# Modulation rows made before the first transposes, with unread matmuls ahead of them, and both parts of the attention weights made by VectorE

**Profile.** How to read it: one execution, slowest core, us unless ns; L and a number is a source line. 1 busy time by engine, 2 the same in 40 slices (tenths; PEclk the granted TensorE clock), 3 DMA queues, 4 the chain that set the end, 5 groups by cost and what they waited for, 6 DMA issues and landing times.

```text
span 808.5 us, 13357 instructions
## 1 busy us (share of the span) xinstructions
PE 777.2 (96%) x4481; PEld 662.9 (82%) x4481; DVE 456.6 (56%) x1096; ACT 323.5 (40%) x532; POOL 309.0 (38%) x318
## 2 busy tenths in 40 slices
PE   5999999998899999999999999999999999999995
PEld 3778878876687989898988989898988889898985
DVE  4767889878764455535553743564365446434341
ACT  3454445535353254415443532453263344423240
POOL 2222566557735233143415143413315052243323
PEclk9999999999999999999999999999999999999998
DMA  9501222225665236143723443453337132232212
GB/s 357 191 31 47 101 99 99 100 99 180 224 202 146 53 84 170 52 89 71 198 54 58 139 90 75 92 166 79 54 95 192 30 51 46 35 62 53 48 33 24
DMA packets 44682, 82.25 MB, mean 102 GB/s; under 512 B 5778, under 2 KB 28634, under 8 KB 44354
## 3 DMA queue, kind: packets, MB, share of 16 engines
q0 software_dynamic: 16576, 26.30, 17.0%
q1 hardware_dynamic: 21124, 36.20, 13.5%
q10 hardware_dynamic: 6912, 18.88, 7.8%
HBM read 55.65 MB, written 26.10 MB: 101 GB/s over the span
## 4 chain that ended last, share of the span: by engine, by line
PE 78%; DVE 8%; issue 4%; POOL 4%; DMA 2%; ACT 1%; DVEq 0%; ACTq 0%; POOLq 0%
PE ps L624 41%; PE ps L636 20%; PE ps L513 4%; POOL xg L1279 3%; PE ps L661 2%; PE ps L607 2%; PE ps L565 2%; PE ps L503 1%; DVE st L902 1%; PE ps L677 1%; DMA gbr<-gbscr,meta 1%; PE ps L485 1%; PE ps L557 1%; DVE X L1070 1%; DMA meta<-xg 1%
## 5 line engine op out<-in xcount | busy, mean ns | idle before, releaser
L1340 POOL DMA_INDIRECT out<-ysb,rowid x67 | 106.9, 1595 | 312.4 <-DVE ysb L1200 275.7
L624 PE MATMUL ps<-xhi,whi 128*128 128x512 f32 x512 | 161.2, 396 | 1.1 <-DVE hf L1183 1.1
L624 PE MATMUL ps<-xhi,wlo 128*128 128x512 f32 x512 | 161.1, 395 | 0.0
L624 PE MATMUL ps<-xlo,whi 128*128 128x512 f32 x512 | 160.8, 395 | 0.2 <-DVE xlo L1152 0.2
L845 ACT ACTIVATE sg<-ps 128x512 f32<-128x512 f32 x128 | 76.5, 598 | 207.6 <-PE ps L624 204.2
L1183 DVE TENSOR_TENSOR hf<-ps,sg 128x512 f32<-128x512 f32 x128 | 88.5, 692 | 117.3 <-ACT sg L845 117.3
L636 PE MATMUL ps<-whi,hhi 128*128 128x256 f32 x512 | 144.7, 283 | 0.0
L636 PE MATMUL ps<-wlo,hhi 128*128 128x256 f32 x512 | 143.5, 280 | 0.0
L636 PE MATMUL ps<-whi,hlo 128*128 128x256 f32 x512 | 143.5, 280 | 0.0
L1172 DVE TENSOR_TENSOR hlo<-hf,hhi 128x512 fp32r<-128x512 f32 x128 | 88.5, 691 | 69.8 <-ACT hhi L824 69.8
L624 PEld LDWEIGHTS ps<-xlo,whi 128*128 128x128 f32 x512 | 96.0, 188 | 24.2 <-DVE xlo L1152 0.6
(11 more groups left out here) (183 smaller groups left out, 925.8 us busy)
## 6 DMA issues: line engine op xcount, KB each, us to landing
raw<-we ACTq DMA_DIRECT2D x48, 384.0 KB, 4.3
rows<-xg SPq DMA_DIRECT2D x20, 512.0 KB, 3.9
raw<-we SPq DMA_DIRECT2D x16, 384.0 KB, 5.1
xg<-padt SPq DMA_DIRECT2D x8, 532.0 KB, 6.5
out<-X SPq DMA_DIRECT2D x8, 512.0 KB, 4.5
modb<-modscr SPq DMA_DIRECT2D x8, 384.0 KB, 4.0
X<-x SPq DMA_DIRECT2D x1, 2560.0 KB, 18.0
X<-x SPq DMA_DIRECT2D x3, 512.0 KB, 11.4
```

Of the source, the lines that this page charges most:

```text
L624: mm = pe.matmul(ps[f % 2 * 2 + n_][:, :], a[:, at:at + P], b_[:, k, :], start=(k == 0 and a is hi and b_ is xhi), stop=(k == KH - 1 and b ...
L1340: pool.indirect_dma_start(out, bass.IndirectOffsetOnAxis(ap=rowid[:, t:t + 1], axis=0), ysb[:, t, :], None, bounds_check=B * S - 1, oob_is ...
```

**Starting point.**

| what | value |
|---|---|
| median of 3 runs | 809.87 us (809.66 to 810.18) |
| the profiled execution's own time | 810.25 us |
| its span in the profile | 808.5 us |
| TensorE busy | 777.2 us, 96% of the span |
| VectorE, ScalarE, GpSimd busy | 456.6, 323.5, 309.0 us |
| chain that ended last, by engine | PE 78%, DVE 8%, issue 4%, POOL 4%, DMA 2%, ACT 1% |
| issue of the loads `A1` (attention weights) and `M2` (modulation) | at 2.27 and 2.74 us |
| first product for `modc` | at 5.62 us |
| transposes of batch 0, and of batch 1 | 12.44 us for 1.94 us, and 29.57 us for 1.04 us |
| `wql` on VectorE (128x1536, difference of two tiles) | 13.80 us for 1.76 us |

**Computes.**

```python
mod = (silu(c) @ wmod).reshape(8, 6, 1, 256)          # c is 8 x 256, wmod 256 x 1536
sa, ca, ga, sb, cb, gb = (mod[:, n] for n in range(6))
ga = (2 * (ga >= 0) - 1) * maximum(abs(ga), 0.25)     # gb likewise
h = layernorm(x) * (1 + ca) + sa
x = x + ga * attention(h, Wqkv, ...)                  # (q k^T) v without softmax, group norm, out projection
h = layernorm(x) * (1 + cb) + sb
x = x + gb * experts(h, gate_w, w1, w2, w3)           # top 2 of 8, routed
```

**Change tried.** The load `M2` is issued ahead of `A1`. TensorE starts with six matmuls of zeros that nobody reads, makes `modc`, runs eight more unread matmuls, and makes the modulation rows there, ahead of the transposes of batch 0. ScalarE copies the rows out of PSUM into `modp` after the `hTh` and `hT` of batch 0; VectorE reads `modp`, and its `modulation_rows()` now stands after the `bd` of step -1 rather than after the `first_stats(1)`. The high part `wqh` is made by VectorE and not by ScalarE, and TensorE waits for `wqh` and `wql` separately. ScalarE's `first_norm(1)` stands behind its `qT`.

```diff
+        modp = h2[1][0:B, :, :].rearrange("p a b -> p (a b)")[:, 0:4 * D].rearrange("p (n d) -> p n d", n=2)
...
+            sp.dma_start(M2[:, :], modb_in).then_inc(mr_ld, 16)
             sp.dma_start(A1[:, :], attp).then_inc(a_ld, 16)
-            sp.dma_start(M2[:, :], modb_in).then_inc(mr_ld, 16)
...
         def _(pe):
+            def warm(n):
+                for _ in range(n):
+                    pe.matmul(ps[0][:, :], gao[:, 0, 0:P], gao[:, 0:2, :].rearrange("p b d -> p (b d)"), start=True, stop=True)
+            pe.wait_ge(gao_z, 1)
+            warm(6)
             pe.wait_ge(mc_ld, 16)
             pe.wait_ge(mc_sil, 3)
...
             mm.then_inc(mc_ps, 1)
+            warm(8)
+            pe.wait_ge(mr_ld, 16)
+            for n, ch in enumerate((2, 4, 3, 5)):
+                for k in range(KH):
+                    mm = pe.matmul(ps[2 + n // 2][0:B, n % 2 * D:(n % 2 + 1) * D], sT[:, k, :],
+                                   wmodb[:, k, (ch - 2) * D:(ch - 1) * D], start=(k == 0), stop=(k == KH - 1))
+            mm.then_inc(mc_ps, 1)
             pe.wait_ge(c_ld, 16)
-            pe.wait_ge(a_ld, 16)
...
                 if isinstance(i, int) and i == -1:
-                    pe.wait_ge(mr_ld, 16)
-                    for n, ch in enumerate((2, 4, 3, 5)):
-                        for k in range(KH):
-                            mm = pe.matmul(ps[2 + n // 2][0:B, n % 2 * D:(n % 2 + 1) * D], sT[:, k, :],
-                                           wmodb[:, k, (ch - 2) * D:(ch - 1) * D], start=(k == 0), stop=(k == KH - 1))
-                    mm.then_inc(mc_ps, 1)
+                    pe.wait_ge(a_ld, 16)
                     pe.wait_ge(ini, 1)
-                    pe.wait_ge(wq_l, 1)
+                    pe.wait_ge(wq_h, 1)
...
                     queries(0, wqh, hTh, hT_r)
+                    if isinstance(i, int) and i == -1:
+                        pe.wait_ge(wq_l, 1)
                     queries(1, wql, hTh, None)
...
             first_norm(0)
-            act.wait_ge(a_ld, 16)
-            act.activation(wqh[:, :, :], wqkv, ACT.Copy).then_inc(wq_h, 1)
...
-                if not cur and nx2:
-                    first_norm(i + 2)
+                if isinstance(i, int) and i == -1:
+                    act.wait_ge(mc_ps, 2)
+                    for n in range(2):
+                        act.activation(modp[:, n, :], ps[2 + n][0:B, :], ACT.Copy).then_inc(mr_cp, 1)
+                    act.wait_ge(a_ld, 16)
                 if nxt:
...
+                if not cur and nx2:
+                    first_norm(i + 2)
...
             dve.wait_ge(a_ld, 16)
+            dve.tensor_copy(wqh[:, :, :], wqkv).then_inc(wq_h, 1)
             dve.wait_ge(wq_h, 1)
...
             def modulation_rows():
-                dve.wait_ge(mc_ps, 2)
-                g2 = (ps[2][0:B, 0:D], ps[3][0:B, D:2 * D])
+                dve.wait_ge(mr_cp, 2)
+                g2 = (modp[:, 0, 0:D], modp[:, 1, D:2 * D])
...
                     first_stats(i + 2)
-                    modulation_rows()
...
                 dve.tensor_tensor(bd[:, :, :].rearrange("p a b -> p (a b)"), ps[6][:, 0:KH * P], c("mask"), ALU.mult)\
                    .then_inc(bd_r, 1)
+                if isinstance(i, int) and i == -1:
+                    modulation_rows()
```

More of the change, by code:

```diff
@@ L238, in adaln_moe_kernel @@
         raw_ld = [sem(f"raw_ld{n}") for n in range(2)]
+        mr_cp = sem("mr_cp")
         mc_exp, mc_sil, mc_ps, mc_v, mc_st, mb_ld = (sem(n) for n in ("mc_exp", "mc_sil", "mc_ps", "mc_v", "mc_st", "mb_ld"))
@@ L483, in step @@
                     wait(pe, x1_r, i * 2)
+                    if isinstance(i, int) and i == 0:
+                        pe.wait_ge(mr_cp, 2)
                     for h in range(KH):
@@ L951, in modulation_rows @@
                 dve.tensor_tensor(modr[:, 4, :], modt[:, 1, 0, :], modt[:, 1, 1, :], ALU.mult)
-                dve.tensor_scalar(modr[:, 1, :], ps[2][0:B, D:2 * D], 1.0, None, ALU.add).then_inc(mc_v, 1)
-                dve.tensor_copy(modr[:, 2, :], ps[3][0:B, 0:D]).then_inc(mc_v, 1)
+                dve.tensor_scalar(modr[:, 1, :], modp[:, 0, D:2 * D], 1.0, None, ALU.add).then_inc(mc_v, 1)
+                dve.tensor_copy(modr[:, 2, :], modp[:, 1, 0:D]).then_inc(mc_v, 1)
                 dve.wait_ge(mc_v, 9)
```

**Estimate beforehand.** TensorE was taken to bound step -1, with VectorE and TensorE nearly level in step 0. VectorE's added 4.4 us less 3.3 us gained leaves 1.1 us: 809.9 + 1.1 = 811.0 us, range 809.5 to 812.9 us.

**Outcome.** About level: a run takes 0.48% more time than it did.

The changed kernel takes 813.74 us (median of 15 runs, 809.85 to 817.28) against 809.84 us before (15 runs, 809.18 to 810.81): 1.0048 times the time, 95% interval 1.0032 to 1.0064. So it is slower by 3.9 us, and its runs spread over 7.4 us where those before spread over 1.6 us. The profiled execution took 812.49 us, 1.25 us under the median.

A forecast was written before the change was run, and what follows sets the result against it.

The forecast's parts named there:

- The cost: VectorE's modulation rows, now between bd and the first statistics of step 0: estimated 4.4 us reading SBUF.
- the gain is given back: At step 0's first statistics: 4.4 us of rows against 3.3 us gained, so 1.1 us later, with TensorE waiting.
- the gain: Step -1 on TensorE: rows leave the gap before batch 0's queries, so queries and bd come 3.3 us earlier.
- The other forecast: The whole kernel's time if VectorE's new place for the modulation rows cost nothing: 806.6 us.
- the way to a clearly slower end: Opening: TensorE stays at the slow cadence, the sixteen matmuls take 6.8 us, all moves 3.3 us more, 814.3 us.

The follow-up runs named there:

- the second trace of the changed kernel: The changed kernel run once more with nothing edited, for another trace of it: 815.19 us (one run).

**Why the prediction was wrong.**

The main cause of the slowdown is the new place of VectorE's modulation rows: behind `bd` (the masked product of keys and values, VectorE's last work of step -1 for TensorE) they stand in front of VectorE's statistics and low parts of step 0, for which TensorE then waits 2.2 and 0.8 us. With the same VectorE instructions put instead between VectorE's four additions to the keys and values of step -1, the kernel took 809.37 us, 4.4 us less than the changed kernel's 813.74 us; with 4.0 us of statistics that nobody reads put behind `bd` in the kernel before, that one took 814.36 us, 4.4 us more than its 809.93 us.

The prediction had this mechanism, and forecast 811.0 us (809.5 to 812.9) from 4.4 us of VectorE work against 3.3 us gained on TensorE. Point by point:

- The cost was right. The rows took VectorE 4.35 us (29.08 to 33.43 us) where 4.4 us were estimated. Each single-source instruction on 8x256 took 0.27 us from SBUF, 0.40 us from PSUM before. The Trainium skill's "VectorE: DVE Perf Modes", section "Why PSUM operands drop a tier", says that fp32 from PSUM is capped at the plain rate; these numbers agree in their direction.
- That the gain is given back was right: TensorE's averages of step 0, which wait for VectorE's statistics, came 2.97 us late, and that shift reached the experts unchanged.
- The step that failed is the gain. It was to be 3.3 us at `bd` and measured 1.03 us (28.74 against 29.77 us). I had let the rows start on TensorE when their load lands (forecast 10.6 us, measured 10.2 us), at the fast cadence, and end at 14.1 us. But the unread matmuls themselves ran at the slow cadence, one in 0.43 us, and the last eight of them held TensorE until 12.47 us. The fast cadence, one matmul in about half that time, came only then, and the transposes started at 16.02 us, 1.9 us later than forecast. The trace of before shows no fast cadence ahead of 16.8 us (transposes of 1.94 instead of 1.04 us, the first modulation rows one in 0.43 us), in work that began at 12.44 us; at that cadence the eight unread matmuls are 3.4 us, which the sum should have held. Leaving all the unread matmuls out would not have brought the gain either: the rows then took 6.35 us, the transposes started at 16.59 us, and the kernel took 812.87 us.
- So 4.4 - 3.3 = 1.1 us became, at the first statistics, 33.35 - 30.12 = 3.2 us. The other forecast, 806.6 us if the new place cost nothing, points to the same step: with the rows put between the additions the kernel took 809.37 us in the median, and its traced run started the queries at 18.98 us, only 0.06 us earlier than before.
- The shift of 2.97 us leaves 0.9 us of the median's 3.9 us, and the spread, for which the prediction had no term. They are explained only in part. In one trace of the changed kernel (815.19 us) TensorE's granted clock stood at 0.58 between 36 and 44 us, right behind TensorE's wait of 2.2 us in step 0, and cost 2.0 us there; in the other (812.49 us) it stayed at 1.00 there. I had named the slow cadence as the way to a clearly slower end, but for the modulation rows, which ran at the fast one in that trace.

What stays open is the spread: 7.4 us for the changed kernel, still 5.0 us with VectorE's rows put between the additions (where TensorE waits only 0.2 us in step 0), 3.3 us with the changed kernel's unread matmuls left out (five of these six runs lie within 0.6 us), 1.9 us with the unread matmuls alone added to the kernel before. So neither the wait in step 0 nor the unread matmuls alone make it. Two causes are likely, and neither is shown. One is the clock behind the wait: the changed kernel's two fastest runs (809.85 and 810.21 us) have the highest mean granted clock, 0.992 and 0.991, and its three slowest (816.36 to 817.28 us) 0.982 to 0.985, though two runs near 812.9 us have 0.985 as well; with the rows between the additions the times do not follow it (805.86 us at 0.992, 810.86 us at 0.990). The other is when the fast cadence comes in the opening: if the eight unread matmuls ran at it, the rows could start when their load lands, at 10.2 us and not at 12.47 us, which I estimate from these two times at 2.3 us. With the rows between the additions the three fastest runs (805.86 to 807.13 us) lie that far under the others, near the 806.6 us forecast for a new place that costs nothing; but no trace of such a run was kept.

**What to carry to other kernels.**

When work is moved off the engine that limits one stage, price the place that it goes to by what stands directly behind it on the engine that takes it: 4.4 us of work on VectorE moved `bd` by about 0.6 us (an estimate from two traces) between additions that wait for TensorE, and 4.0 us of work cost the kernel 4.4 us in front of statistics that TensorE waits for. Unread matmuls that are to raise a clock can take their time at the slow cadence first, as here at 0.43 us each; count them at that cadence, and end them where the awaited load lands. An experiment that hands work to a third engine can bring a wait of its own: the rows on GpSimd took 13.1 us, the load that depends on them came too late, and TensorE waited 2.85 us for what is made from it.

**What the runs showed of the hardware.**

TensorE's cadence in the opening was not the same from run to run of like code. In four traces that begin with the same six unread matmuls of zeros, the sixteen small products behind them took 3.55 or 3.56 us, and the eight unread ones after that 3.48 to 3.76 us; in a fifth, the kernel before with the unread matmuls added, they took 2.21 and 2.10 us. A matmul of 512 columns every 0.43 us is the lower of TensorE's two levels (1.2 and 2.4 GHz), one every 0.23 us the upper: the first came from 41.18 to 42.89 us in the second trace of the changed kernel, where the granted clock is 0.50, the second in the same stretch of the first trace, at 1.00. The profile's column of the granted clock reads 1.00 through the opening of these four traces, slow cadence and all, so that the level is read here from the matmuls. In the fifth trace it had risen by the end of the small products, at 7.92 us; in the others it rose between about 12.5 and 14.8 us, at the end of the eight unread matmuls or in the modulation rows behind them, which took 3.62, 3.62, 3.83 and 4.58 us. The Trainium skill's "TensorE: Matmul & The Clock Gate", section "What's actually happening", says that throttled is the default state, that activity releases it, and that the place of the change varies by about 500 ns from run to run. The traces agree with the first two (each of them begins at the slow cadence); here the place varied by over 2 us between four like openings, and by some 5 us and more against the fifth.

The clock also fell after short waits: TensorE waited 2.64 us ahead of its transposes in the kernel before with unread matmuls, and the granted clock was 0.73 over the 6.4 us that followed; a wait of 2.85 us in the kernel with the rows on GpSimd was followed by 0.57 from 46 to 50 us; a wait of 2.2 us in step 0 was followed by 0.58 from 36 to 44 us in one trace of the changed kernel, and by 1.00 in the other.
